# Values projected ahead of the share products, three banks for the transposes, one bank for the sums over heads

## The chip, the cores and the metric

One core of a Trainium2 chip runs the whole program. The metric is device time in microseconds (us) of one execution. PE is the matmul engine (TensorE), PEld its weight loads, DVE the vector engine, ACT the scalar engine, POOL is GpSimd, SP issues the transfers.

## The reference, cut to what matters

Tokens of 4 batches of 512 positions are embedded in 128 features. Then come a causal attention (layer 0, 8 heads of 128), a small modulated feed-forward network, a second attention without a mask (layer 1, 8 heads of 64) and a mixture of 64 experts of which 42 are used.

```
q, k, v = x Wq, x Wk, x Wv            # per head h
p       = softmax(q k^T)              # 512 x 512 for each batch and head
y       = sum over h of (p v) Wu[h]   # = p (x Wv Wu), by head
h       = h + y
```

The kernel folds the matrices of a head beforehand: M = Wq^T Wk (for the scores x M x^T) and N = Wv Wu (for the output). So a head computes y += p x N, and the product of three can be taken as (p x) N or as p (x N).

## The kernel before, in words

Everything is kept transposed, features on the partitions, 512 tokens in a row, and each operand of a matmul is split in a high and a low part of type fp32r, so each product is three matmuls (lines 177 to 179). PSUM has eight banks of 128 x 512.

The attention of both layers is one pipeline over 64 heads n (layer 0 is n 0 to 31, layer 1 is 32 to 63, eight heads to a batch). A head has four query chunks k = 0 to 3 of 128. In layer 0 the order of chunks is 3, 2, 1, 0 and only what the mask lets through is computed (512, 384, 256, 128 columns); layer 1 has 512 columns everywhere. Step n of each engine's program works on several heads at once, in an order written out by hand:

- PE (line 1422): `scores(n, 0)`, `scores(n, 1)`, `mix(n-2, 0)`, `turn(n-1, 0)`, `mix(n-2, 1)`, `turn(n-1, 1)`, `query(n+1)`, `scores(n, 2)`, side work "a", `mix` and `turn` of chunk 2, `scores(n, 3)`, side work "b", `mix` and `turn` of chunk 3, `project(n-3)`, side work "c". PE takes its instructions in this order: where one waits, all behind it wait.
- `query` puts x M in bank 0; ACT (line 611) and DVE (line 1011) split it. `scores` (lines 1368 to 1375) goes to banks 1 and 2 in turn and waits for the exp of two chunks before. DVE takes the maximum (line 1021, `top`), ACT the exp (line 621, `exps`), DVE the reciprocal of the sum (line 1034, `over`), POOL (line 401) scales chunks 0 to 2 and DVE (line 1073) chunk 3.
- `turn` (line 1390) transposes the shares p into banks 3 and 4 in turn, and waits until its bank was read, which is `pt_lo` of the transpose two earlier. ACT (line 630) and DVE (line 1028, `part`) split them. DVE does part 3 of head m two steps later than its scores, between `top(0)` and `top(1)`.
- `mix` (line 1406) adds x times the shares in bank 6 over the four chunks. Its left operand are the batch's tokens turned around (XTB): `tokens` transposes them on PE in bank 5 once for each batch (line 1190), and ACT (line 500) and DVE (line 825) split them. When the four chunks are done, ACT (line 650) and DVE (line 1068) split the 128 x 512 result, and the next head's mix waits for that.
- `project` (line 1417) multiplies it by N and sums the eight heads of a batch in bank 7. DVE adds bank 7 to the residual (line 1044) in step 8b + 3, the fourth step of the next batch; the first `project` of the next batch, at the end of that step, waits for it.

The side work is that of other batches: layer norms (mean, variance, spread), the feed-forward network of a batch (steps f = 1 to 16 after `start_of`), and the router. It goes through bank 5. In f = 6 to 8 DVE mixes the weights of the network, eight instructions of 1029 columns for each batch (line 882, `modulate`), three to a step, at places "a", "b" and "c". In step f = 6 of the router DVE has three `drop`s (lines 933 and 937), at "a", "b" and "c", each of four maxima and four replacements. On DVE the side work "a" stands ahead of `top(2)` and "b" ahead of `top(3)`.

`heads` (lines 1205, 1206) forms the folded matrices of layer 1, two heads at a time, over those of layer 0. After the last head comes the router of the last batch and then a loop over the experts, from 760 us to the end, which the change doesn't touch; POOL starts to split expert weights when the last sum over heads is done.

## Time and profile before

| | us |
|---|---|
| median of 3 runs | 1449.93 (1449.64 to 1452.02) |
| the profiled execution's own time | 1452.95 |
| its span | 1451.1 |
| first scores, step 0 | 47.7 |
| first scores of step 32 (layer 1) | 329.3 |
| last product of step 64 ends | 693.6 |
| expert loop under way | 760 |

Steps are counted by the first matmul of `scores(n, 0)` (line 1368). Lines 177 to 179 are those of the helper that issues the three matmuls of a product, so they have many callers; which caller it is, is told by the order of the step. In a table of stretches the columns are: stretch, length, busy us and count of PE, PEld, DVE, ACT and POOL, granted clock of PE (1.00 is 2.4 GHz), busy share of the DMA engines, GB/s. In a timeline the columns are start, duration, engine, line, operation, tiles, sizes, count, and in brackets the engine's idle time ahead of it with what ended that.

### The profile page before, as it was taken

What the parts mean: (1) busy time and instruction counts of PE and PEld (TensorE: products, weight loads), DVE (VectorE), ACT (ScalarE), POOL (GpSimd) and SP (SyncE); (2) the same over time, 40 slices, a digit from 0 to 9 for tenths busy, and PEclk for the clock granted to TensorE, in tenths of its full rate; (3) what the DMA queues carried; (4) which work ended last, traced back from release to release, by engine and by line L of the source; (5) the groups of instructions that cost most, each with busy time, mean ns of one, the idle gap of its engine ahead of it and who ended that gap; (6) DMA issues with size and microseconds to landing.
All of it is one profiled execution on the core that took longest, in us unless ns stands there. A gap on an engine that the chain in (4) does not pass through costs nothing.

```text
span 1451.1 us, 20133 instructions
## 1 busy us (share of the span) xinstructions
PE 1369.7 (94%) x6566; PEld 1096.4 (76%) x6566; DVE 1236.8 (85%) x1816; ACT 1005.3 (69%) x1603; POOL 629.8 (43%) x684
## 2 busy tenths in 40 slices
PE   5899889898998999999699999999999999999998
PEld 4688767676776877777468888888888888888886
DVE  5677867868888787888579999999999999999998
ACT  5666555565755766766457777777777777777776
POOL 0333334553444534324315554554455455544550
PEclk9899989999999999999789999999999999999999
DMA  5200000000000000000023223332332233223231
GB/s 174 84 1 1 1 0 1 1 8 11 22 1 8 2 1 1 1 1 1 1 92 133 109 108 126 127 108 108 130 123 108 108 134 119 108 109 138 115 137 58
DMA packets 22715, 95.16 MB, mean 66 GB/s; under 512 B 3008, under 2 KB 4544, under 8 KB 14272
## 3 DMA queue, kind: packets, MB, share of 16 engines
q1 hardware_dynamic: 22656, 94.42, 17.8%
q8 instruction: 32, 0.52, 0.1%
q14 instruction: 27, 0.22, 0.1%
HBM read 92.83 MB, written 1.57 MB: 65 GB/s over the span
## 4 chain that ended last, share of the span: by engine, by line
PE 79%; DVE 12%; ACT 5%; issue 2%; POOL 1%; DMA 0%; DVEq 0%; ACTq 0%
PE banks L177 21%; PE banks L178 21%; PE banks L179 21%; PE banks L1390 5%; DVE arena_f L882 3%; PE banks L1372 3%; PE banks L1368 2%; PE banks L1375 2%; DVE small L1021 2%; ACT arena_f L621 2%; DVE arena_f32r L1028 1%; ACT arena_f32r L630 1%; PE banks L1218 1%; PE banks L1225 1%; DVE arena_f32r L1011 1%
## 5 line engine op out<-in xcount | busy, mean ns | idle before, releaser
L1100 DVE TENSOR_TENSOR arena_f<-arena_f 128x1024 f32<-128x1024 f32 x256 | 351.9, 1375 | 29.4 <-DMA arena_f<-comb 13.8
L1096 DVE TENSOR_TENSOR arena_f32r<-arena_f,arena_f32r 128x1024 fp32r<-128x1024 f32 x256 | 345.9, 1351 | 15.2 <-ACT arena_f32r L671 14.2
L177 PE MATMUL banks<-arena_f32r 128*128 128x512 f32 (+3 forms) x848 | 347.8, 410 | 5.3 <-DVE arena_f32r L1068 4.2
L695 ACT ACTIVATE arena_f<-banks,arena_f 128x1024 f32<-128x1024 f32 x252 | 281.8, 1118 | 82.1 <-PE banks L179 82.1
L179 PE MATMUL banks<-arena_f32r 128*128 128x512 f32 (+3 forms) x848 | 328.7, 388 | 0.0
L178 PE MATMUL banks<-arena_f32r 128*128 128x512 f32 (+3 forms) x848 | 328.7, 388 | 0.0
L671 ACT ACTIVATE arena_f32r<-arena_f 128x1024 fp32r<-128x1024 f32 x256 | 272.8, 1066 | 77.6 <-PE banks L179 75.8
L416 POOL TENSOR_TENSOR arena_f32r<-arena_f,constants 128x256 fp32r<-128x256 f32 x128 | 169.3, 1322 | 349.0 <-DMA arena_f<-in_ew 303.3
L401 POOL TENSOR_TENSOR arena_f<-arena_f,small 128x512 f32<-128x512 f32 (+2 forms) x192 | 181.4, 959 | 304.8 <-DVE small L1034 304.8
L621 ACT ACTIVATE arena_f<-banks,small 128x512 f32<-128x512 f32 (+3 forms) x256 | 155.4, 607 | 144.2 <-DVE small L1021 140.2
L177 PE MATMUL banks<-normed_hi,arena_f32r 128*128 128x512 f32 x596 | 244.8, 411 | 6.0 <-ACT arena_f L676 6.0
L179 PE MATMUL banks<-normed_hi,arena_f32r 128*128 128x512 f32 x596 | 238.5, 400 | 0.0
L178 PE MATMUL banks<-normed_lo,arena_f32r 128*128 128x512 f32 x596 | 238.3, 400 | 0.0
L419 POOL TENSOR_TENSOR arena_f32r<-arena_f,arena_f32r 128x256 fp32r<-128x256 f32 x128 | 190.4, 1487 | 10.0
L177 PEld LDWEIGHTS banks<-arena_f32r 128*128 128x128 f32 x848 | 163.3, 193 | 41.1 <-DVE arena_f32r L1068 5.4
L1028 DVE TENSOR_TENSOR arena_f32r<-banks,arena_f32r 128x512 fp32r<-128x512 f32 (+3 forms) x256 | 150.4, 587 | 47.3 <-ACT arena_f32r L630 42.9
L178 PEld LDWEIGHTS banks<-arena_f32r 128*128 128x128 f32 x848 | 163.0, 192 | 32.0 <-issue 3.6
L179 PEld LDWEIGHTS banks<-arena_f32r 128*128 128x128 f32 x848 | 162.0, 191 | 32.3
L630 ACT ACTIVATE arena_f32r<-banks 128x512 fp32r<-128x512 f32 (+3 forms) x256 | 131.5, 514 | 56.8 <-PE banks L1390 55.5
L1021 DVE TENSOR_REDUCE small<-banks 128x1 f32<-128x512 f32 (+3 forms) x256 | 149.2, 583 | 12.1 <-PE banks L1375 11.7
L1390 PE MATMUL banks<-constants,arena_f 128*128 128x128 f32 x832 | 139.5, 283 | 13.0 <-DVE arena_f32r L1028 11.9
L1390 PEld LDWEIGHTS banks<-constants,arena_f 128*128 128x128 f32 x832 | 106.7, 145 | 43.4 <-issue 17.3
(181 smaller groups left out, 1667.9 us busy)
## 6 DMA issues: line engine op xcount, KB each, us to landing
arena_f<-comb SPq DMA_DIRECT2D x63, 1024.0 KB, 4.8
arena_f<-in_ew SPq DMA_DIRECT2D x64, 257.0 KB, 2.7
arena_f<-in_ffn SPq DMA_DIRECT2D x1, 4630.5 KB, 14.1
arena_f<-in_a SPq DMA_DIRECT2D x1, 2048.0 KB, 11.0
arena_f<-in_tok SPq DMA_DIRECT2D x1, 1024.0 KB, 5.1
arena_f<-in_a SPq DMA_DIRECT2D x4, 256.0 KB, 7.6
out<-residual SPq DMA_DIRECT2D x2, 512.0 KB, 2.6
comb<-arena_f SPq DMA_DIRECT2D x1, 512.0 KB, 4.3
```

The costliest lines, as they stand in the source:

```text
L177: pe.matmul(o, w_hi, x_hi, start=start, stop=False, **kw)
L178: pe.matmul(o, w_hi, x_lo, start=False, stop=False, **kw)
L179: return pe.matmul(o, w_lo, x_hi, start=False, stop=stop, **kw)
L401: P.tensor_tensor(PB[i][:, k, 0:w], PB[i][:, k, 0:w], RDEN[:, 4 * i + k:4 * i + k + 1].to_broadcast([128, w]), ALU.mult)\
L419: P.tensor_tensor(WLO[i][:, c], WRAW[i][:, c], WHI[i][:, c].bitcast(F32), ALU.subtract)\
L621: A(PB[i][:, k, 0:w], bank(SBANK[k])[:, 0:w], ACT.Exp, bias=NMAX[:, 4 * i + k:4 * i + k + 1], accum_out=DEN[:, 4 * i + k:4 * i + k + 1]).t ...
L671: A(HHI[k % 2], HG[k % 4], ACT.Copy).then_inc(s["hh"], 1)
L695: g = A(HG[k % 4], bank(4 + 2 * (k % 2), 2), ACT.Gelu, bias=WRAW[i][:, 512 + k // 2:513 + k // 2])
L1021: V.tensor_reduce(NMAX[:, 4 * i + k:4 * i + k + 1], bank(SBANK[k])[:, 0:w], AX.X, ALU.max, negate=True).then_inc(s["nmax"], 1)
L1096: V.tensor_tensor(HLO[k % 2], HG[k % 4], HHI[k % 2].bitcast(F32), ALU.subtract).then_inc(s["hl"], 1)
L1100: V.tensor_tensor(HG[k % 4], HG[k % 4], CB[i][:, 1024 * (k % 2):1024 * (k % 2) + 1024], ALU.mult)\
L1390: ins = pe.transpose(bank(3 + k % 2)[:, 128 * c:128 * (c + 1)], PB[m % 2][:, ORDER[l].index(c), 128 * j:128 * (j + 1)], ident)
```

## The change

- `project`, `tokens`, XTB, OHI and OLO are gone. A new operation `values(n)` puts x N in bank 0: for a pair of heads p = n // 2 it takes half of the 512 tokens in step n (two blocks of 128 tokens), so that heads 2p and 2p + 1 are ready after step 2p + 1. The tokens are the stationary operand and the matrices of both heads (256 columns) the moving one: six matmuls of 256 columns. ACT and DVE split the result to UHI and ULO.
- `values(n)` stands on PE between `scores(n, 3)` and side work "b"; it waits until `query(n+1)` was read from bank 0, and `query(n+1)` waits for the split of `values(n-1)`.
- `mix` now multiplies values by shares and adds in bank 7 over chunks and over all eight heads. The residual's sum is taken in step 8b + 2 on DVE, and the first `mix` of the next batch, early on PE in the same step, waits for it.
- Bank 6 is free, and `turn` goes round banks 3, 4 and 6, waiting for the transpose three earlier.
- On DVE `top(2)` stands ahead of side work "a" and `top(3)` ahead of "b". All side work starts one step earlier, `heads` two to one steps earlier.
- PE's loop has 66 steps in place of 67.

```
-        XTB = [ra(1024 * i, 1024) for i in range(2)]
-        OHI = [ra(15360 + 1024 * i, 512) for i in range(2)]
-        OLO = [ra(15872 + 1024 * i, 512) for i in range(2)]
+        UHI = [ra(0, 1024), ra(15360, 1024)]
+        ULO = [ra(1024, 1024), ra(16384, 1024)]
...
+        def value_half(n):
+            return 1 - n % 2 if layer(n) == 0 else n % 2
+        def y_bank(b):
+            return bank(7)
+        def turn_bank(m, k):
+            return bank((3, 4, 6)[(4 * m + k) % 3])
...
-        HEADS = {0: (30, "b"), 1: (32, "b"), 2: (33, "a"), 3: (34, "c")}
+        HEADS = {0: (28, "a"), 1: (29, "b"), 2: (31, "b"), 3: (33, "b")}
         def start_of(b):
-            return H * (b + 1) + 2
+            return H * (b + 1) + 1
...
-            pool.wait_ge(s["y_mm"], 2 * B)
+            pool.wait_ge(s["av"], 4 * NH)
...
ACT:
+            def values(n):
+                p, z = n // 2, value_half(n)
+                act.wait_ge(s["u_mm"], n + 1)
+                if p >= 2:
+                    act.wait_ge(s["av"], 8 * p - 8)
+                A(UHI[p % 2][:, 512 * z:512 * (z + 1)], bank(0), ACT.Copy).then_inc(s["u_hi"], 1)
...
-                if third:
-                    p = n - 2
-                    act.wait_ge(s["av"], 4 * p + 4)
-                    A(OHI[p % 2], bank(6), ACT.Copy).then_inc(s["o_hi"], 1)
                 if first:
+                    values(n)
                     exps(3)
...
DVE:
-                if n % H == 3 and n > H:
+                if n % H == 2 and n > H:
                     b = batch(n) - 1
-                    dve.wait_ge(s["y_mm"], b + 1)
+                    dve.wait_ge(s["av"], 4 * H * (b + 1))
...
-                beside(n, "a")
                 if first:
                     top(2)
+                beside(n, "a")
                 if second:
                     part(n - 1, 2)
                 if first:
                     over(2, 3)
+                    top(3)
                 beside(n, "b")
                 if first:
-                    top(3)
-                if third:
-                    p = n - 2
-                    dve.wait_ge(s["o_hi"], p + 1)
-                    V.tensor_tensor(OLO[p % 2], bank(6), OHI[p % 2].bitcast(F32), ALU.subtract).then_inc(s["o_lo"], 1)
-                if first:
+                    values(n)
                     over(3, 4)
...
PE:
-                if n:
+                if n == 1:
                     pe.wait_ge(s["q_lo"], n)
+                if n > 1:
+                    pe.wait_ge(s["u_lo"], n - 1)
...
-                if 4 * m + k >= 2:
-                    pe.wait_ge(s["pt_lo"], 4 * m + k - 1)
+                if 4 * m + k >= 3:
+                    pe.wait_ge(s["pt_lo"], 4 * m + k - 2)
...
+                if m % 2 == 0 and k % 2 == 0:
+                    pe.wait_ge(s["u_lo"], 2 * p + 1 + k // 2)
+                if g == 0 and k == 0 and b >= 1:
+                    pe.wait_ge(s["y_add"], b - 1 + 1)
+                v = slice(256 * j + 128 * (m % 2), 256 * j + 128 * (m % 2) + 128)
                 pe.wait_ge(s["pt_lo"], 4 * m + k + 1)
+                three(pe, y_bank(b)[:, at:512], UHI[p % 2][:, v], ULO[p % 2][:, v], PTHI[k][:, at:512], PTLO[k][:, at:512],
+                      (g, k) == (0, 0), (g, k) == (H - 1, 3), skip_group_check=True).then_inc(s["av"], 1)
...
+            def values(n):
+                p, z, b = n // 2, value_half(n), chunk(n)
+                g = 2 * (p % (H // 2))
+                if n + 1 < NH:
+                    pe.wait_ge(s["q_lo"], n + 2)
+                w_hi, w_lo = MNH[:, g:g + 2, 2, :], MNH[:, g:g + 2, 3, :]
+                for i in range(2):
+                    at = 512 * b + 128 * (2 * z + i)
+                    o = bank(0)[:, 256 * i:256 * (i + 1)].rearrange("p (h c) -> p h c", h=2)
+                    ins = three(pe, o, XHI[:, at:at + 128], XLO[:, at:at + 128], w_hi, w_lo, True, True)
+                ins.then_inc(s["u_mm"], 1)
```

## Rows read from the trace of the kernel before

**Rows 1.** Page, busy time by engine: us, share of span, instructions.

```profile
PE 1369.7 (94%) x6566; PEld 1096.4 (76%) x6566; DVE 1236.8 (85%) x1816; ACT 1005.3 (69%) x1603; POOL 629.8 (43%) x684
```

**Rows 2.** Busy us (count) by stretch: PE, PEld, DVE, ACT, POOL, clock, DMA.

```profile
47.70:691.90 644.20, 598.12 (x3277) 479.04 (x3278) 515.54 (x1133) 404.43 (x1016) 264.10 (x408) 0.96 0.01 4
163.20:208.10 44.90, 37.30 (x188) 29.18 (x186) 35.54 (x71) 22.02 (x60) 13.91 (x14) 0.85 0.00 1
246.50:289.70 43.20, 35.90 (x200) 28.28 (x200) 36.67 (x76) 22.94 (x63) 19.99 (x28) 0.92 0.00 1
329.30:382.40 53.10, 44.43 (x228) 34.05 (x227) 46.09 (x82) 29.02 (x69) 20.83 (x28) 0.97 0.08 23
426.70:476.50 49.80, 43.72 (x206) 33.37 (x206) 44.42 (x75) 28.16 (x62) 21.16 (x28) 0.93 0.02 6
521.40:550.20 28.80, 24.63 (x114) 18.75 (x113) 24.09 (x80) 16.83 (x42) 9.22 (x19) 0.88 0.00 1
607.00:631.00 24.00, 20.70 (x102) 16.00 (x100) 20.80 (x72) 15.54 (x41) 7.15 (x7) 0.93 0.00 0
```

**Rows 3.** Waits of PE, 47.7 to 691.9: sum us, times, longest.

```profile
PE banks L1368 <- ACT arena_f L621: 23.7, 23, 2.8
PE banks L1390 <- DVE arena_f32r L1028: 11.9, 12, 1.7
PE banks L1225 <- ACT arena_f L512: 3.0, 5, 0.8
```

**Rows 4.** Timeline of PE, step 10: start, us, instruction.

```profile
117.42 0.40 PE L1368 MATMUL banks<-normed_hi,arena_f32r 128*128 128x512 f32 x1
...
118.90 0.22 PE L177 MATMUL banks<-arena_f32r 128*128 128x128 f32 x1
...
119.44 0.28 PE L178 MATMUL banks<-arena_f32r 128*128 128x256 f32 x1
119.56 0.28 PE L179 MATMUL banks<-arena_f32r 128*128 128x256 f32 x1
...
120.37 0.40 PE L178 MATMUL banks<-normed_lo,arena_f32r 128*128 128x512 f32 x1
120.60 0.40 PE L179 MATMUL banks<-normed_hi,arena_f32r 128*128 128x512 f32 x1
...
122.53 0.44 PE L177 MATMUL banks<-arena_f32r 128*128 128x512 f32 x1
...
124.41 0.39 PE L1368 MATMUL banks<-normed_hi,arena_f32r 128*128 128x512 f32 x1
```

**Rows 5.** Timeline of DVE, step 10.

```profile
118.45 0.69 DVE L1021 TENSOR_REDUCE small<-banks 128x1 f32<-128x512 f32 x1 [0.25 <-PE banks L1375]
119.06 0.68 DVE L1028 TENSOR_TENSOR arena_f32r<-banks,arena_f32r 128x512 fp32r<-128x512 f32 x1
...
121.70 0.69 DVE L1011 TENSOR_TENSOR arena_f32r<-banks,arena_f32r 128x512 fp32r<-128x512 f32 x1
```

**Rows 6.** Groups by line and form: total us, mean ns, idle before.

```profile
L882 DVE SCALAR_TENSOR_TENSOR arena_f<-arena_f,small 128x1029 f32<-128x1029 f32 x32 | 44.4, 1388 | 0.1
...
L1044 DVE TENSOR_TENSOR residual<-banks,residual 128x512 f32<-128x512 f32 x8 | 5.5, 683 | 1.1 <-PE banks L179 1.1
```

**Rows 7.** Timeline of all engines, 171 to 194 us.

```profile
176.35 0.41 PE L1390 MATMUL banks<-constants,arena_f 128*128 128x128 f32 x2 [1.66 <-DVE arena_f32r L1028]
...
178.78 1.79 DVE L882 SCALAR_TENSOR_TENSOR arena_f<-arena_f,small 128x1029 f32<-128x1029 f32 x1
...
181.65 0.46 PE L1368 MATMUL banks<-normed_hi,arena_f32r 128*128 128x512 f32 x1 [0.61 <-ACT arena_f L621]
```

**Rows 8.** Timeline of PE, transposes of the tokens in step 5.

```profile
85.94 0.60 PE L1190 MATMUL banks<-constants,normed 128*128 128x128 f32 x4
86.29 0.42 PE L177 MATMUL banks<-arena_f32r 128*128 128x384 f32 x1
```

**Rows 9.** Timeline of PE, first product of step 65.

```profile
695.83 0.56 PE L177 MATMUL banks<-arena_f32r 128*128 128x512 f32 x1 [2.22 <-DVE arena_f32r L1068]
```

More of the change, by code:

```diff
@@ L221, in vocabulary_tower @@
                   "turned": (7, "b"), "first": (7, "c")}
-        HEADS = {0: (30, "b"), 1: (32, "b"), 2: (33, "a"), 3: (34, "c")}
+        HEADS = {0: (28, "a"), 1: (29, "b"), 2: (31, "b"), 3: (33, "b")}
         def start_of(b):
-            return H * (b + 1) + 2
-        PLACES = [((H * bb - 3, "a"), ("tokens", bb)) for bb in range(2 * B)]
-        PLACES += [(HEADS[p], ("heads", p)) for p in HEADS]
+            return H * (b + 1) + 1
+        PLACES = [(HEADS[p], ("heads", p)) for p in HEADS]
         for b_ in range(B):
@@ L495, in first_norm @@
                     A(bchunk(XHI, c), bchunk(XN, c), ACT.Copy).then_inc(s["x_hi0"], 1)
-            def tokens(bb):
-                act.wait_ge(s["side_mm"], until("tokens", bb))
-                A(XTB[bb % 2][:, 0:512], bank(5), ACT.Copy).then_inc(s["xtb_hi"], 1)
             def heads(p):
@@ L566, in beside @@
             def beside(n, at):
-                for bb in range(1, 2 * B):
-                    if (n, at) == (H * bb - 3, "a"):
-                        tokens(bb)
                 for p in HEADS:
@@ L613, in step @@
             def step(n):
-                first, second, third = n < NH, 1 <= n <= NH, 2 <= n <= NH + 1
+                first, second = n < NH, 1 <= n <= NH
                 m = n - 1
@@ L658, in _ @@
             A(SM[:, 146:147], EPS, ACT.Exp)
-            tokens(0)
             query(0)
-            for n in range(NH + 2):
+            for n in range(NH + 1):
                 step(n)
@@ L950, in beside @@
             def beside(n, at):
-                for bb in range(1, 2 * B):
-                    if (n, at) == (H * bb - 3, "a"):
-                        tokens(bb)
                 for p in HEADS:
@@ L1007, in beside @@
                         share(b)
+            def values(n):
+                p, z = n // 2, value_half(n)
+                half = slice(512 * z, 512 * (z + 1))
+                dve.wait_ge(s["u_hi"], n + 1)
+                V.tensor_tensor(ULO[p % 2][:, half], bank(0), UHI[p % 2][:, half].bitcast(F32), ALU.subtract)\
+                    .then_inc(s["u_lo"], 1)
             def query(n):
@@ L1184, in own @@
                 return side_bank(kind, b)
-            def tokens(bb):
-                o = own("tokens", bb)
-                for j in range(4):
-                    ins = pe.transpose(o[:, 128 * j:128 * (j + 1)],
-                                       XN[:, 512 * (bb % B) + 128 * j:512 * (bb % B) + 128 * (j + 1)], ident)
-                ins.then_inc(s["side_mm"], 1)
             def heads(p):
@@ L1292, in beside @@
             def beside(n, at):
-                for bb in range(1, 2 * B):
-                    if (n, at) == (H * bb - 3, "a"):
-                        tokens(bb)
                 for p in HEADS:
@@ L1398, in mix @@
                 at = first_query(l, j)
-                x = XTB[batch(m) % 2]
-                if k == 0:
-                    if m % H == 0:
-                        pe.wait_ge(s["side_read"], until("tokens", batch(m)))
-                    if m:
-                        pe.wait_ge(s["o_lo"], m)
-                pe.wait_ge(s["pt_lo"], 4 * m + k + 1)
-                three(pe, bank(6)[:, at:512], x[:, 128 * j:128 * (j + 1)], x[:, 512 + 128 * j:512 + 128 * (j + 1)],
-                      PTHI[k][:, at:512], PTLO[k][:, at:512], k == 0, k == 3, skip_group_check=True)\
-                    .then_inc(s["av"], 1)
@@ L1410, in project @@
-            def project(p):
-                g, bb = p % H, batch(p)
-                pe.wait_ge(s["o_lo"], p + 1)
-                if g == 0 and bb:
-                    pe.wait_ge(s["y_add"], bb)
-                w = MNH[:, g]
-                ins = three(pe, bank(7), w[:, 2, :], w[:, 3, :], OHI[p % 2], OLO[p % 2], g == 0, g == H - 1,
-                            skip_group_check=True)
-                if g == H - 1:
-                    ins.then_inc(s["y_mm"], 1)
+                p, g, b = m // 2, m % H, batch(m)
@@ L1422, in step @@
             def step(n):
-                first, second, third, fourth = n < NH, 1 <= n <= NH, 2 <= n <= NH + 1, n >= 3
+                first, second, third = n < NH, 1 <= n <= NH, 2 <= n <= NH + 1
                 if first:
@@ L1427, in step @@
                     scores(n, 1)
-                for k in range(2):
-                    if third:
-                        mix(n - 2, k)
-                    if second:
-                        turn(n - 1, k)
+                if third:
+                    mix(n - 2, 0)
+                if second:
+                    turn(n - 1, 0)
+                if third:
+                    mix(n - 2, 1)
+                if second:
+                    turn(n - 1, 1)
                 if n + 1 < NH:
@@ L1443, in step @@
                     scores(n, 3)
+                    values(n)
                 beside(n, "b")
@@ L1455, in _ @@
             pe.wait_ge(s["ln_out"], NC)
-            tokens(0)
             query(0)
-            for n in range(NH + 3):
+            for n in range(NH + 2):
                 step(n)
```

32 lines of the change are left out of this document (14 added, 18 removed).

## The prediction, made before the change was built or run

> **What bounds the kernel now.** I read the busy shares first, then the stretches, then PE's waits, then single steps. PE is busy 94% of the span [rows 1], and from the first scores to the last mixes (47.7 to 691.9 us) it is busy 598.1 of 644.2 us [rows 2]. The expert loop behind it isn't touched, so all of the gain has to come from some 46 us of PE's idle time here, from time at the lower clock (the granted clock averages 0.96 in this stretch), and from work taken away. A quiet step leaves nothing: step 10 runs from 117.42 to 124.41, 6.99 us, without a wait of PE [rows 4]. PE's named waits are for the exp ahead of scores, 23.7 us, and for the low part of a transpose ahead of the next one, 11.9 us [rows 3]. They sit where DVE has side work. The six crowded stretches of rows 2 (four with the weight mixing, two with the router's drops) last 44.9 + 43.2 + 53.1 + 49.8 + 28.8 + 24.0 = 243.8 us, and DVE is busy 207.6 of them, 85%, against 80% over the whole attention. There DVE and its chains set the pace, not PE. So the change helps only as far as it shortens DVE's chains, lets PE run ahead of them, or takes work from quiet steps.
>
> **The exchange of work.** `project` was three matmuls of 512 columns, `values` is six of 256. Start to start, one of 512 takes 120.60 - 120.37 = 0.23 us and one of 256 takes 119.56 - 119.44 = 0.12 us [rows 4]: 0.70 against 0.70 us a step. ACT and DVE evict 128 x 512 each in both. I take 0; the bounds are 0 and, from 6 x 0.12 - 3 x 0.23 = 0.03 us, 2 us over 64 steps.
>
> The Trainium skill (TensorE: Matmul & The Clock Gate, "The mechanism") says that a weight load overlaps a matmul in flight only when their row groups differ. By it the three extra loads of a step wouldn't hide; at the 107 ns that the page's formula gives for 128 columns that is an estimate of 20 us over 64 steps. This trace doesn't agree: 0.12 us start to start at 256 columns holds the load too.
>
> **Tokens go.** In step 5 the four transposes take 86.29 - 85.94 = 0.35 us of PE [rows 8], and the product behind them starts about 0.09 us slower. All seven inside the pipeline stand in steps where PE is not waiting: 7 x 0.44 = 3.1 us. The first, ahead of `query(0)`, also holds up ACT and DVE by an eviction: 1.0 us. Together -4.1 us; bounds -2 and -6.
>
> **The sum over heads in one bank: a new wait.** In a batch's third step PE does two scores and then wants bank 7, at 118.90 in step 10 [rows 4]. DVE does `top(0)` from 118.45 and part 3 from 119.06 [rows 5], so the residual's sum could start at 119.66 and, at 0.683 us [rows 6], end at 120.35. PE waits 1.45 us, and everything of the step is queued behind it. Before, the same sum had the whole step to finish. It comes seven times. Three are quiet (steps 10, 50, 58): 4.4 us. Four (18, 26, 34, 42) follow the weight mixing, where PE waits for DVE at this point already, as in 176.35, 1.66 us for a transpose's low part [rows 7]; there I count 0.7 each, 2.8 us. Together +7.2 us. Bounds: 3 if DVE's lag hides the four and part of the rest; 15 if DVE's lag is added, because one mixing instruction is 1.39 us [rows 6], and 7 x 1.45 + 4 x 1.2 is 15.
>
> **Three banks and the maxima ahead of the side work.** The waits of a second transpose for part 3 of the head before (12 waits, 11.9 us) go, since three banks ask for one transpose earlier. What is late next is the scores: they need the exp, which needs DVE's maximum. Before, a mixing instruction of 1.79 us at 178.78 stood ahead of `top(2)`, and PE's scores waited until 181.65 [rows 7]; now `top(2)` and `top(3)` go first. But DVE has the same instructions to do, and where it is the bound PE's waits only move. What can be won is DVE's idle time in the six stretches, 243.8 - 207.6 = 36.2 us [rows 2], and the lead that PE has when a stretch ends. That lead is mostly taken back by the new wait on bank 7, which ties PE to DVE in the step behind the mixing. DVE's wait for its own exp in each step stays. So I take 0.35 us in each of the 20 crowded steps, -7 us. Bounds: 0 and -32 (PE's 23.7 + 11.9 us of waits, less some 3 that stand outside the stretches).
>
> **Values stand ahead of side work "b".** The variance matmuls come 0.7 us later, and ACT's squares, for which they waited 3.0 us in 5 waits [rows 3], are then ready: -1.5 us, bounds 0 and -3. The new wait of `values` for the split of the query costs nothing in the quiet step: it would issue at 122.53 [rows 4] and DVE ends its part at 122.39 [rows 5]. The cover is thin, 0.14 us. Where DVE is late, in the crowded steps, PE will wait there in place of waiting at the next scores. Behind `values` on PE stand side work "b" and the last `mix` and `turn` of the step; ACT's `exps(3)` stands behind its split of the values, as it stood behind that of the mixed tokens. If the cover were gone in quiet steps, 0.1 us in each of 64 would be 6 us; I leave that to the range. In steps 0 to 2 `values` is new work for PE, 2 us, but PE waits for DVE's chain there; DVE's added split costs at most 0.7 us, which I leave in the range.
>
> **The end.** At 695.83 PE had waited 2.22 us for the low part of the mixed tokens, which stood behind three drops of the router [rows 9], and its first matmul took 0.56 us where 0.44 is usual [rows 4], the lower clock. Now neither exists, and there is one step less. But the drops move into step 63, which is full. I take -2 us; bounds +2 and -6. POOL's start on the expert weights hangs on the same point and moves with it.
>
> Sum: -4.1 + 7.2 - 7 - 1.5 - 2 = -7.4 us. The profiled execution took 1452.95 us (span 1451.1), so 1445.5 by its own account; the median of the runs is 3.0 lower, 1449.93, which gives **1442.5 us**.
>
> **Rivals.**
> - *The waits really go, and the clock stays up.* The crowded stretches have granted clocks of 0.85 to 0.97 [rows 2]. If the maxima put first win 24 us of the 36.2, and the end 4, the sum is -4.1 + 7.2 - 24 - 1.5 - 4 = -26, about 1424. For it: scores waits are the largest item. Against it: DVE's load in these steps is unchanged.
> - *Waits only move.* DVE is the bound, nothing is won there, and bank 7 costs its full 10.2: -4.1 + 10.2 - 1.5 - 2 = +2.6, with the start's 0.7 about 1452; with half of it about 1450. No change that can be measured.
> - *Bank 7 holds PE behind a late DVE, slower.* One mechanism: the first mix of a batch waits for a DVE that comes out of the mixing behind by more than an instruction. The price is 15 us, with nothing won in the crowded steps: -4.1 + 15 - 1.5 - 2 = +7.4, 1457. With nothing won in the crowded steps it makes the kernel measurably slower from 1.5 us a wait on, with my 7 us won from 2.5 us.
> - *Weight loads don't hide.* A load's own row is 1096.4 / 6566 = 0.167 us [rows 1]; 192 more of them in the open are 32 us: 1474. Rows 4 speak against it. The page of the Trainium skill named above would have it so.
> - *It removes no work* beyond the tokens: that is so, and is already in the sum.
>
> **How the numbers follow.** Forecast as worked out (1435 to 1448) 0.49; the big gain 0.17; waits only move 0.17; bank 7 slower 0.15; weight loads 0.02. A measurement of this kernel can tell about 0.2%, 2.9 us, from no change, so "faster" is under 1447.0 and "slower" over 1452.8. Faster: most of the forecast (0.46) and the big gain, 0.63. Same: the rest of the forecast, most of "waits only move", 0.20. Slower: 0.17. The range reaches from the middle of the big gain to the slower case, 1427 to 1456; the likeliest case alone is 1435 to 1448.
>
> **What would show it.** PE's rows after: the transposes no longer wait for the low part of an earlier one; a wait of the first mix in steps 10, 50 and 58 for DVE's sum, near 1.45 us; value matmuls 0.12 us apart; DVE's busy time in the attention lower by 5.5 us (the eight splits of the tokens) and not more; the crowded steps a little shorter with DVE's idle time in them down from 36 us; no wait of 2.2 us at the end. The prediction is wrong if the bank 7 waits are over 2 us each, if a wait for the query's split shows up in every step, or if PE's scores waits fall by more than 20 us and the stretches shorten with them.

## The result, and the profile after

The changed kernel takes 1444.84 us (median of 5 runs, 1443.32 to 1447.25), the kernel before 1452.02 (median of 5 runs, the three on record and two more): 0.9957 of it, 95% interval 0.9941 to 0.9972. That is -7.2 us by the medians and -6.2 by the ratio; the forecast was -7.4, from 1449.93 to 1442.5. The total came out near. The two largest terms that it was added up from did not, and they erred in opposite directions, so that the total fits is luck. The profiled execution has a span of 1442.6 us.

The page, busy time by engine, against [rows 1]:

```profile
PE 1356.6 (94%) x6726; PEld 1099.3 (76%) x6726; DVE 1227.8 (85%) x1808; ACT 1004.6 (70%) x1595; POOL 629.2 (44%) x684
```

DVE lost 9.0 us of work: 5.5 for the eight splits of the tokens, as forecast, and 2.9 more in one small instruction of the layer norms (L850), whose 15 executions in the attention took 237 ns each for 433. There are 160 more matmuls (192 more for `values` than for `project`, 32 transposes of tokens fewer), but PE's busy time is down by 13.1 us.

The stretches of the attention, to be laid against [rows 2]: first scores to the last part of step 63, then four stretches with the weight mixing and two with the drops, each one step earlier than before. Columns: stretch, length, busy us (count) of PE, PEld, DVE, ACT, POOL, granted clock, DMA share, GB/s.

```profile
45.80:684.00 638.20, 588.49 (x3430) 483.94 (x3430) 506.81 (x1148) 404.32 (x1010) 261.81 (x408) 0.97 0.01 4
154.33:197.97 43.64, 33.76 (x199) 27.16 (x198) 35.16 (x71) 22.38 (x60) 13.00 (x14) 0.92 0.00 1
234.56:279.89 45.33, 35.62 (x213) 28.73 (x212) 37.23 (x76) 23.13 (x62) 18.68 (x28) 0.92 0.00 1
318.87:370.05 51.18, 43.67 (x229) 35.12 (x229) 42.40 (x80) 27.53 (x66) 19.52 (x28) 0.90 0.05 16
413.91:465.83 51.92, 44.05 (x221) 34.13 (x221) 44.05 (x76) 28.16 (x62) 21.16 (x28) 0.93 0.02 6
509.38:534.20 24.82, 21.57 (x124) 16.87 (x121) 21.80 (x77) 14.56 (x35) 8.57 (x18) 1.00 0.00 1
593.43:615.43 22.00, 19.77 (x110) 15.21 (x107) 19.78 (x71) 14.55 (x35) 6.57 (x7) 1.00 0.00 1
```

The six last 238.9 us, where those of before lasted 243.8: 4.9 less. DVE's idle time in them is 238.9 - 200.4 = 38.5 us, where it was 36.2. The prediction expected it to go down; it did not.

The waits of PE, 46 to 684 us (sum us, times, longest), to be laid against [rows 3]. "L176 <- issue" is the first matmul of `mix` where it waits for bank 7: the profile names no releaser for it, but all seven stand at the head of that product, in steps 10, 18, 26, 34, 42, 50 and 58.

```profile
PE banks L1363 <- ACT arena_f L631: 19.9, 18, 2.6
PE banks L176 <- issue: 16.2, 7, 2.9
PE banks L176 <- DVE arena_f32r L1016: 4.7, 12, 0.8
```

The transposes no longer wait for the low part of an earlier one (11.9 us before), and the scores' waits fell from 23.7 to 19.9. In their place stand 16.2 us at bank 7, where the prediction wrote 7.2, and 4.7 us of `values` waiting for the split of the query. Two waits of a transpose for which the view names no releaser are new as well, 1.43 us in step 33 and 1.05 in step 41. The transpose of step 33 starts at 342.83, just after DVE's product of chunk 3 (L1045), which stands behind a mixing instruction, has ended at 342.73. Steps without side work are as long as before: 6.98 us in layer 0, and 8.76 for 8.83 in layer 1.

PE in step 50, a step without mixing or drops, with the wait at bank 7 (start, duration, engine, line, operation, tiles, sizes, count, idle time ahead and what ended it):

```profile
542.93 0.48 PE L1363 MATMUL banks<-normed_hi,arena_f32r 128*128 128x512 f32 x1
...
544.17 0.40 PE L1370 MATMUL banks<-normed_hi,arena_f32r 128*128 128x512 f32 x1
546.42 0.47 PE L176 MATMUL banks<-arena_f32r 128*128 128x512 f32 x1 [1.84 <-issue]
...
547.89 0.63 PE L177 MATMUL banks<-arena_f32r 128*128 128x512 f32 x1
548.32 0.63 PE L178 MATMUL banks<-arena_f32r 128*128 128x512 f32 x1
...
550.88 0.56 PE L1363 MATMUL banks<-normed_hi,arena_f32r 128*128 128x512 f32 x1
...
556.19 0.48 PE L1363 MATMUL banks<-normed_hi,arena_f32r 128*128 128x512 f32 x1
```

DVE in the same step:

```profile
543.75 0.77 DVE L1045 TENSOR_SCALAR arena_f<-arena_f,small 128x512 f32<-128x512 f32 x1
544.44 0.68 DVE L1026 TENSOR_REDUCE small<-banks 128x1 f32<-128x512 f32 x1
545.04 0.67 DVE L1033 TENSOR_TENSOR arena_f32r<-banks,arena_f32r 128x512 fp32r<-128x512 f32 x1
545.64 0.67 DVE L1056 TENSOR_TENSOR residual<-banks,residual 128x512 f32<-128x512 f32 x1
...
548.45 0.69 DVE L1033 TENSOR_TENSOR arena_f32r<-banks,arena_f32r 128x512 fp32r<-128x512 f32 x1 [1.54 <-ACT arena_f32r L640]
```

PE is ready for bank 7 at 544.6 and gets it at 546.42, when the residual's sum (L1056) is done. PE stands for 1.84 us. DVE, which has run dry, then stands for 1.54 us until a transpose and its split exist. And from 547.6 to about 551 PE runs at the lower clock: 0.43 us from start to start (547.89, 548.32), where 0.23 is usual. Step 50 took 556.19 - 542.93 = 13.26 us. The drop of the clock does not always come with this wait, as an experiment below shows.

After the weight mixing the wait is longer. DVE in steps 17 and 18; the first score of step 18 was at 181.4:

```profile
184.15 0.69 DVE L1011 TENSOR_TENSOR arena_f32r<-banks,arena_f32r 128x512 fp32r<-128x512 f32 x1 [0.88 <-ACT arena_f32r L617]
...
185.15 1.22 DVE L887 TENSOR_TENSOR arena_f32r<-arena_f,arena_f32r 128x1024 fp32r<-128x1024 f32 x1
186.28 0.68 DVE L1026 TENSOR_REDUCE small<-banks 128x1 f32<-128x512 f32 x1
186.88 0.68 DVE L1033 TENSOR_TENSOR arena_f32r<-banks,arena_f32r 128x512 fp32r<-128x512 f32 x1
187.48 0.68 DVE L1056 TENSOR_TENSOR residual<-banks,residual 128x512 f32<-128x512 f32 x1
```

L887, the split of the mixed weights, stands ahead of `top(0)`, part 3 and the sum, so PE waited 2.83 us. DVE's lag is added here, as the prediction's upper bound had it. The seven waits are 1.38, 1.84 and 1.56 us in steps 10, 50 and 58, and 2.83, 2.83, 2.87 and 2.84 in steps 18, 26, 34 and 42.

The end: the mixed tokens and their split are gone, but the drops of step 63 are now waited for inside the step, and the last sum is waited for as well.

```profile
684.48 1.08 PE L1385 MATMUL banks<-constants,arena_f 128*128 128x128 f32 x4 [2.21 <-issue]
...
690.66 0.60 PE L1278 MATMUL banks<-constants,arena_f 128*64 128x128 f32 x4 [1.75 <-DVE arena_f L948]
...
696.47 1.10 PE L1214 MATMUL banks<-residual,constants 128*128 128x512 f32 x2 [0.88 <-DVE residual L1056]
```

From the first score of step 63 (672.82) to the end of the last sum (696.32) it takes 23.5 us; before, from 677.27 to 704.01, 26.7.

### The profile page after: what moved, and what is told of

Read it like the earlier page. It is cut to its first block, busy times and chain, and to the rows that moved or that the text cites. A ratio compares the mean times of both kernels' runs of the same rounds, so it can differ in the third digit from the quotient of the medians.

```text
span 1442.6 us, 20488 instructions
## 1 busy us (share of the span) xinstructions
PE 1356.6 (94%) x6726; PEld 1099.3 (76%) x6726; DVE 1227.8 (85%) x1808; ACT 1004.6 (70%) x1595; POOL 629.2 (44%) x684
## 4 chain that ended last, share of the span: by engine, by line
PE 80%; DVE 12%; ACT 4%; issue 3%; POOL 0%; DMA 0%; DVEq 0%; ACTq 0%; POOLq 0%
PE banks L176 21%; PE banks L177 21%; PE banks L178 21%; PE banks L1385 5%; DVE arena_f L882 3%; PE banks L1367 3%; PE banks L1363 2%; PE banks L1370 2%; DVE small L1026 2%; DVE arena_f32r L1033 1%; ACT arena_f32r L640 1%; DVE arena_f32r L1016 1%; ACT arena_f L631 1%; PE banks L1214 1%; DVE arena_f32r L1011 1%
## 5 line engine op out<-in xcount | busy, mean ns | idle before, releaser
L176 PE MATMUL banks<-arena_f32r 128*128 128x512 f32 (+3 forms) x784 | 314.7, 401 | 17.3 <-issue 16.2
L411 POOL TENSOR_TENSOR arena_f<-arena_f,small 128x512 f32<-128x512 f32 (+2 forms) x192 | 176.6, 935 | 316.8 <-DVE small L1039 316.8
L178 PE MATMUL banks<-arena_f32r 128*128 128x512 f32 (+3 forms) x784 | 302.2, 385 | 0.0
L177 PE MATMUL banks<-arena_f32r 128*128 128x512 f32 (+3 forms) x784 | 301.8, 385 | 0.0
L176 PE MATMUL banks<-normed_hi,arena_f32r 128*128 128x512 f32 x596 | 246.3, 413 | 7.4 <-ACT arena_f L682 6.0
L176 PEld LDWEIGHTS banks<-arena_f32r 128*128 128x128 f32 x784 | 150.0, 191 | 53.1 <-issue 22.3
L177 PEld LDWEIGHTS banks<-arena_f32r 128*128 128x128 f32 x784 | 149.6, 191 | 31.2 <-issue 3.6
L178 PEld LDWEIGHTS banks<-arena_f32r 128*128 128x128 f32 x784 | 149.0, 190 | 29.1
L1026 DVE TENSOR_REDUCE small<-banks 128x1 f32<-128x512 f32 (+3 forms) x256 | 148.5, 580 | 11.8 <-PE banks L1370 11.4
L176 PEld LDWEIGHTS banks<-normed_hi,arena_f32r 128*128 128x128 f32 x596 | 114.2, 192 | 31.3 <-ACT arena_f L682 6.8
```

Source lines behind the costliest of these rows:

```text
L176: pe.matmul(o, w_hi, x_hi, start=start, stop=False, **kw)
L177: pe.matmul(o, w_hi, x_lo, start=False, stop=False, **kw)
L178: return pe.matmul(o, w_lo, x_hi, start=False, stop=stop, **kw)
L411: P.tensor_tensor(PB[i][:, k, 0:w], PB[i][:, k, 0:w], RDEN[:, 4 * i + k:4 * i + k + 1].to_broadcast([128, w]), ALU.mult)\
L1026: V.tensor_reduce(NMAX[:, 4 * i + k:4 * i + k + 1], bank(SBANK[k])[:, 0:w], AX.X, ALU.max, negate=True).then_inc(s["nmax"], 1)
```

## The experiments

Theory A: the wait at bank 7 costs far more than the 7.2 us written for it, and what it takes back hides gains of the same size, above all from the maxima put first. Its rival, theory B: the terms are as predicted, each some us. Later came theory C: DVE is so busy in the crowded steps that its load, not its order, sets their length. Ratios are to the kernel before, with 95% intervals; 0.001 is 1.45 us, and the changed kernel itself stands at 0.9957. A granted clock given as a mean is that of all executions of a kernel, where the changed kernel has 0.976.

**The sum first on DVE.** The changed kernel, with the residual's sum moved from behind `top(0)` and part 3 to ahead of them.

```
+                if n % H == 2 and n > H:
+                    ...
+                    V.tensor_tensor(bchunk(HT, b % B), y_bank(b), bchunk(HT, b % B), ALU.add).then_inc(s["y_add"], 1)
                 if first:
                     top(0)
                 if third:
                     part(n - 2, 3)
```

> The changed kernel with one edit: DVE takes the sum of a batch (bank 7 into the residual) ahead of top(0) and part 3 in step 8b + 2, not behind them. Theory A (the wait of the first mix for bank 7 is on the path, 16.2 us over seven places in the trace of the changed kernel: 1.38, 2.83, 2.83, 2.87, 2.84, 1.84, 1.56): the sum ends about 1.28 us (one maximum and one split) earlier relative to the scores, so the seven waits fall by 7 x 1.3 = 9 us to some 7, and the time falls by 6 to 9 us against the changed kernel, to a ratio of 0.990 to 0.992 to the kernel before. Theory B (DVE is the bound, PE's waits only move): the waits fall by the same but the time by under 2 us, ratio 0.995 to 0.997, since DVE has the same work in the same steps.

Measured: 1433.13 us, 0.9867 [0.9849, 0.9886], by the ratios 13 us faster than the changed kernel, for a sum moved up two places. PE in step 50:

```profile
537.13 0.48 PE L1363 MATMUL banks<-normed_hi,arena_f32r 128*128 128x512 f32 x1
...
538.38 0.40 PE L1370 MATMUL banks<-normed_hi,arena_f32r 128*128 128x512 f32 x1
539.41 0.47 PE L176 MATMUL banks<-arena_f32r 128*128 128x512 f32 x1 [0.64 <-issue]
```

Step 50 as a stretch, first in the changed kernel, then here (columns as in the table of stretches above):

```profile
542.90:556.20 13.30, 11.46 (x55) 8.85 (x53) 8.93 (x17) 6.99 (x16) 4.42 (x5) 0.87 0.00 1
```

```profile
537.10:547.60 10.50, 9.86 (x54) 7.64 (x53) 8.88 (x17) 6.87 (x16) 4.41 (x5) 1.00 0.01 2
```

The wait is 0.64 us, 1.20 shorter, and the granted clock stays at 1.00, where it averaged 0.87. DVE and ACT do the same work, and PE's busy time is down by 1.6 us. The step took 10.50 us, 2.76 less than 13.26. Only part of that is the wait's own. In the two versions below that leave bank 7 as it is and change something else, two banks for the transposes and the maxima back, the same wait stands in step 50 (1.84 and 1.83 us) and the clock stays at 1.00; the step then takes 11.7 us. With two banks for the transposes:

```profile
548.80 0.47 PE L176 MATMUL banks<-arena_f32r 128*128 128x512 f32 x1 [1.84 <-issue]
```

```profile
545.30:557.00 11.70, 9.86 (x54) 7.64 (x53) 8.87 (x17) 6.88 (x16) 4.41 (x5) 1.00 0.01 2
```

So 1.2 us less wait is worth 1.2 us at the same clock, and the 1.6 us more are those of the lower clock. Step 58 says the same, with the clock at 1.00 in both: 11.42 us with a wait of 1.56, 10.22 with 0.36. Over the attention:

```profile
PE banks L1363 <- ACT arena_f L631: 19.9, 19, 2.6
PE banks L176 <- issue: 6.6, 6, 1.7
```

9.6 us of waits went at bank 7, and none came at the scores. Between the two profiled executions the span is 11.3 us shorter. The mean granted clock is 0.9794 for 0.9756; the difference, taken of 1440 us, is an estimated 5 us of the 13.

**Two banks for the sums.** The sum over heads alternates between banks 7 and 6, and the transposes fall back to banks 3 and 4.

```
         def y_bank(b):
-            return bank(7)
+            return bank(7 - b % 2)
         def turn_bank(m, k):
-            return bank((3, 4, 6)[(4 * m + k) % 3])
+            return bank(3 + k % 2)
...
-                if g == 0 and k == 0 and b >= 1:
-                    pe.wait_ge(s["y_add"], b - 1 + 1)
+                if g == 0 and k == 0 and b >= 2:
+                    pe.wait_ge(s["y_add"], b - 1)
```

> The changed kernel with the sums over heads in banks 7 and 6 in turn by batch, so that the first mix of a batch waits only for the sum of two batches before; the transposes go back to banks 3 and 4 with the wait for the transpose two earlier. Theory A: the 16.2 us of bank 7 waits are gone; what comes back is the wait of a transpose for the low part of an earlier one, 11.9 us before the change, but only where DVE is late. Net gain 4 to 10 us against the changed kernel, ratio 0.989 to 0.993. Theory B (waits only move): ratio 0.995 to 0.997. If the third bank of the transposes is what won the time: slower than the changed kernel, ratio about 1.000.

Measured: 1431.56 us, 0.9848 [0.9821, 0.9875], the fastest version of this study. The bank 7 wait is gone, and step 50 takes 9.60 us, against 11.70 with the wait of 1.84 at the same clock. Single executions differ with the clock: the one of 1423.44 us had a mean of 0.985, the one of 1436.02 had 0.974. The transposes' waits are back:

```profile
PE banks L1385 <- DVE arena_f32r L1033: 22.3, 16, 3.3
PE banks L1363 <- ACT arena_f L631: 6.1, 10, 2.2
```

**Two banks for the transposes, one for the sums.** Only the transposes' half of that edit.

> The changed kernel with the transposes in banks 3 and 4 only (wait for the transpose two earlier); bank 7 as changed. It takes the third bank away alone. If the 11.9 us of waits that it removed were on the path: 5 to 10 us slower than the changed kernel, ratio 0.999 to 1.003. If they only move to the next wait (scores for an exp, or bank 7), as I hold: within 2 us, ratio 0.995 to 0.997, with waits of line 1385 for line 1033 back in the crowded steps and the waits for bank 7 smaller by about as much.

Measured: 1448.04 us, 0.9972 [0.9961, 0.9983]; 0.15% slower than the changed kernel, some 2 us, with intervals that overlap. The view of waits says why it is so little:

```profile
PE banks L1385 <- DVE arena_f32r L1033: 18.0, 12, 3.3
PE banks L176 <- issue: 15.7, 7, 2.8
PE banks L1363 <- ACT arena_f L631: 7.1, 10, 2.1
```

18.0 + 7.1 = 25.1 us, where the changed kernel has 19.9 in the scores' waits alone. The third bank lets PE pass a transpose only to wait at the next scores. This run is also the partner of the one before it: they differ in the second bank for the sums alone, 0.9972 to 0.9848, or 18 us (14 to 22) for the whole of the wait at bank 7, which is 15.7 us here. Some 5 of the 18 are clock, by the means of 0.979 and 0.975.

**The sum later.** For the price of a us: the sum behind `top(1)`, 0.6 us later.

> The changed kernel with the sum of a batch behind top(1) on DVE in place of ahead of it: the wait of the first mix for bank 7 grows by one maximum, 0.6 us start to start, in each of seven steps, with DVE's load unchanged. Theory A (each of these waits is on the path): 4 to 5 us slower than the changed kernel, ratio 0.9985 to 0.9995. Theory B (DVE's load decides): no change, 0.9955 to 0.9965.

Measured: 1450.75 us, 1.0001 [0.9991, 1.0010], 0.44% or 6 us slower than the changed kernel, for 7 x 0.6 = 4.2 us. The waits at bank 7 sum to 19.9 us, 3.7 more. The mean granted clock is 0.972 for 0.976.

```profile
PE banks L176 <- issue: 19.9, 7, 3.5
```

**The maxima back.** The changed kernel with DVE's old order: "a" ahead of `top(2)`, "b" ahead of `top(3)`.

```
-                if first:
-                    top(2)
                 beside(n, "a")
+                if first:
+                    top(2)
...
                     over(2, 3)
-                    top(3)
                 beside(n, "b")
                 if first:
+                    top(3)
```

> The changed kernel with DVE's order of before in this: side work a ahead of top(2), side work b ahead of top(3). It takes the maxima put first away alone. If the order is what won in the crowded steps: 5 to 10 us slower than the changed kernel, ratio 0.999 to 1.003, with more waits of scores for the exp. If DVE's load is all that counts: within 2 us, ratio 0.995 to 0.997.

Measured: 1460.72 us, 1.0061 [1.0049, 1.0074], 15 us slower than the changed kernel.

```profile
PE banks L1363 <- ACT arena_f L631: 29.6, 31, 2.8
```

The scores' waits are 9.7 us more, in 31 places for 18. The mean granted clock is 0.9707 for 0.9756, in the same way an estimated 7 us of the 15.

**The maxima first, alone.** The kernel before with that one edit.

> The kernel before with one edit of the change: DVE takes top(2) ahead of side work a and top(3) ahead of side work b. Putting the old order back into the changed kernel cost 1.04% (ratio 1.0061 against 0.9957), 15 us. If the order is worth as much by itself: ratio 0.988 to 0.992. If it is worth this much only together with the rest (scores that are ready earlier meet a transpose that waits for part 3 of the head before, in two banks, and an exp of chunk 3 behind the split of the mixed tokens): ratio 0.994 to 1.000.

Measured: 1438.42 us, 0.9912 [0.9899, 0.9924], 13 us faster. This part alone gives more than the whole change. The mean granted clock, 0.978 for 0.977, has little part in it. In the profile the scores' waits fall from 23.7 to 9.2 us and those of the transposes rise from 11.9 to 19.6. The third mixing stretch, to be laid against its row in [rows 2]:

```profile
330.23:379.23 49.00, 42.95 (x228) 32.79 (x226) 45.28 (x82) 28.61 (x68) 20.17 (x28) 1.00 0.08 25
```

DVE does 45.3 us of work in 49.0 us, for 46.1 in 53.1. Over the six crowded stretches its idle time is 30.6 us, where it was 36.2.

**Without the turned tokens.** The kernel before, turning and splitting the tokens of the first batch only and using them for all batches, so it leaves out seven of the eight turnings.

> The kernel before with the tokens turned around once, for the first batch, and not for the seven others, whose mixes take the first batch's tokens (this part of the computation is left out). It measures what the transposes and their two splits cost: 7 x 0.44 = 3.1 us by the prediction, ratio 0.998. If they are hidden: 1.000. If their evictions cost as well: 7 us, 0.995.

Measured: 1448.78 us, 0.9988 [0.9978, 0.9998]. Some 1.7 us, from 0.3 to 3.2. Step 5 of the changed kernel is 6.97 us for 7.44, 0.47 less, as predicted. In the profile of this run the seven steps with a turning are 2.6 us shorter together: 5, 13, 37, 45 and 53 by 0.47, 0.82, 0.41, 0.44 and 0.45, while 21 and 29 keep their 11.26. The 3.1 us of the prediction lie within the interval.

**Side work one step later,** as it was before:

```
         def start_of(b):
-            return H * (b + 1) + 1
+            return H * (b + 1) + 2
```

> The changed kernel with all side work of the batches one step later, as it was before (ACT's loop one step longer for it), so that the wait for bank 7 in step 8b + 2 falls in f = 8 of the weight mixing and not behind it. If the step earlier only shortens the end (drops in step 63 and not 64, 3.2 us from the first scores of step 63 to the last sum): 2 to 4 us slower than the changed kernel, ratio 0.998 to 0.9995. If a bank 7 wait in f = 8 is longer still: 5 to 8 us slower, 0.999 to 1.002. If the place doesn't matter: 0.9955 to 0.9965.

Measured: 1447.78 us, 0.9975 [0.9963, 0.9987], 0.18% slower than the changed kernel, with intervals that overlap. With the mixing then in step 18 too, the wait at bank 7 grows to 4.7 us at its longest:

```profile
PE banks L176 <- issue: 20.2, 7, 4.7
```

That is 4.0 us more, but in the profiles it is not where this version loses. From the first scores to the end of the last sum it takes 649.9 us (46.50 to 696.35), the changed kernel 650.5 (45.78 to 696.32). The scores' waits are 13.4 us for 19.9. The 3.2 us by which its span is longer stand behind the last sum, where the router of the last batch, a step later too, comes ahead of the loop over the experts.

**Is it DVE's load?** On top of the sum put first, the product of chunk 3 goes from DVE to POOL.

```
-                for k in range(3):
+                for k in range(4):
                     w = seen(l, ORDER[l][k])
...
                     over(3, 4)
-                    last_product()
...
```

PE's waits for the products follow.

> The batch sum first on DVE (ratio 0.987 by itself), and the product of chunk 3 moved from DVE to POOL: DVE loses 32 products of 0.55 us and 32 of 0.31 us, 0.43 us a step, and POOL gains about 1.0 and 0.4 us in their place. Theory A, where DVE sets the pace (the crowded steps) every us off it comes back: 20 x 0.43 = 8.6 us, so about 1424, ratio 0.981. Theory B, the product of chunk 3 becomes the last of POOL's chain and ends some 0.5 to 1 us later than on DVE, so the transpose that needs it waits even in quiet steps, which nothing else makes longer: a quiet step would show more than 6.98 us (layer 0) or 8.76 us (layer 1), the ratio 0.99 or more. Theory C, neither: 0.987 again.

Measured: 1433.13 us, 0.9871 [0.9856, 0.9886], the same as without it (0.9867). The page:

```profile
PE 1357.3 (95%) x6726; PEld 1101.2 (77%) x6726; DVE 1211.1 (85%) x1744; ACT 1005.0 (70%) x1595; POOL 682.9 (48%) x748
```

DVE is busy 17.6 us less than with the sum first alone (1228.7), and the time didn't move. In the waits a new one stands:

```profile
PE banks L1362 <- ACT arena_f L631: 18.9, 16, 2.3
PE banks L1382 <- POOL arena_f L411: 9.1, 6, 3.1
```

That is theory B of its expectation, but in six steps only, and not in quiet ones. The longest, 3.1 us, is in step 63; that of step 33, 2.5 us, stands behind a product of POOL that took 2.01 us where 1.04 is usual. So the 8.6 us of its theory A did not come as a whole. Some steps are shorter (18: 14.33 us for 15.30; 50: 9.71 for 10.50), others longer (33: 15.49 for 13.16), and part of that is the clock: 0.88 for 0.78 in step 18, 0.78 for 1.00 in step 33. How much a lighter DVE would give without POOL's delay wasn't tried.

**Is it the order alone?** Part 2 of the shares goes ahead of side work "a" too, with the sum first and then with two banks for the sums.

```
                 if first:
                     top(2)
-                beside(n, "a")
                 if second:
                     part(n - 1, 2)
+                beside(n, "a")
```

> The batch sum first on DVE, and part 2 of the shares ahead of side work a as well. If the order on DVE ahead of a mixing instruction is what pays, as with the maxima: mix 2 and the transpose behind it are released 1.4 us earlier in the 12 mixing steps, where part of it is already covered, so some 5 us, ratio 0.983 to 0.984. If PE's lead in those steps is used up by the scores' waits alone, nothing: 0.987. If side work a, now later, delays the chain of the mixing, up to 0.990.

> Two banks for the sums over heads, two for the transposes, and part 2 of the shares ahead of side work a. Two banks alone gave 0.985, with 22.3 us of PE's waits for the low part of an earlier transpose; part 2 earlier is what a transpose in two banks waits for. If these waits set the crowded steps, 8 us go: 0.979 to 0.980. If they only stand for DVE's load, 0.985 again.

Measured: 1450.44 us, 0.9991 [0.9982, 1.0000], and 1455.54 us, 1.0024 [1.0014, 1.0033]. The second was expected faster or the same, the first at most up to 0.990; by the ratios they are 18 and 25 us slower than without the edit. DVE in step 28 of the first:

```profile
295.01 0.41 DVE L1026 TENSOR_REDUCE small<-banks 128x1 f32<-128x256 f32 x1
296.62 0.56 DVE L1033 TENSOR_TENSOR arena_f32r<-banks,arena_f32r 128x384 fp32r<-128x384 f32 x1 [1.20 <-ACT arena_f32r L640]
297.10 0.41 DVE L833 SCALAR_TENSOR_TENSOR arena_f32r<-banks,arena_f32r 128x256 fp32r<-128x256 f32 x1
```

Part 2 needs a transpose and ACT's split, which come only 1.2 us after `top(2)`. The side work (L833 and what follows) filled that gap; now DVE stands, and the side work, and what waits for it, comes late. DVE's idle time ahead of the parts over the whole kernel, with the sum first alone and with this edit (a group of the page: line, engine, operation, sizes, count, busy us, mean ns, idle us before, what ended it):

```profile
L1033 DVE TENSOR_TENSOR arena_f32r<-banks,arena_f32r 128x512 fp32r<-128x512 f32 (+3 forms) x256 | 150.3, 587 | 55.6 <-ACT arena_f32r L640 50.9
```

```profile
L1033 DVE TENSOR_TENSOR arena_f32r<-banks,arena_f32r 128x512 fp32r<-128x512 f32 (+3 forms) x256 | 150.4, 588 | 72.4 <-ACT arena_f32r L640 67.9
```

16.8 us more, which is nearly the 18 us lost. A maximum is different: its input, the scores, is mostly there when its turn comes. DVE's idle time ahead of all 256 maxima is 13.2 us with the sum first, ahead of the 256 parts 55.6.

**The rest of the change.** The changed kernel with the sum first and the maxima back.

> The changed kernel without two of its parts: the batch sum goes first on DVE (bank 7's wait mostly gone), and DVE's old order of maxima and side work is back. What is left of the change: values for projections, no turned tokens, three transpose banks, the earlier side work, the shorter end. If the effects add up, 1.0043 x 0.9908 x 0.9957 = 0.9967 of the kernel before times what chance there is: 0.9970, some 4 us faster, of which the tokens are 1.7. If bank 7's wait and the maxima pay for the same thing (PE late behind the mixing), most of the loss comes back when either is undone, and the ratio is 1.000 or more.

Measured: 1451.31 us, 0.9995 [0.9985, 1.0006]. So what is left of the change without the maxima first, and with most of bank 7's wait gone, shows nothing that can be measured: tokens, third bank, early side work and shorter end, less the 7.1 us of waits at bank 7 that this version still has. The effects don't quite add: 0.9970 would have been the sum. (The expectation's product has a slip; its factors should be 1.0104 for the maxima and 0.9910 for the sum, and with them it is 0.9970.) Putting the maxima first gives 0.88% in the kernel before, 1.04% in the changed one, and 1.28% with the sum first as well. That a wait that PE is spared is worth more where it doesn't meet another right behind would fit this; no run shows it.

**What the clock has in it.** In the profiled executions, from the first scores of step 0 to those of step 63, and the part of it with PE at its lower level, 1.2 GHz, summed from the traces' clock records:

| | us | at the lower level | mean clock of all executions |
|---|---|---|---|
| kernel before | 629.5 | 47.7 | 0.975 to 0.977 |
| changed kernel | 627.0 | 37.5 | 0.976 |
| sum first | 616.2 | 32.3 | 0.979 |
| two banks for the sums | 612.9 | 32.4 | 0.979 |
| sum later | 631.4 | 42.1 | 0.972 |
| maxima back | 639.6 | 52.0 | 0.971 |
| kernel before, maxima first | 620.1 | 41.6 | 0.978 |

In step 50, 3.4 us at the lower level cost 1.6 us. At that price, an estimate, the clock has 7 of the 12.6 us by which "maxima back" is longer than the changed kernel here, and 2 of the 10.8 us of "sum first" (5 of its 13 by the means over all executions). A version with longer waits mostly has more time at the lower level too, so an edit's worth is that of the waits and of the clock together, and the clock's part differs from one execution to the next.

## Why the prediction was right, and where it wasn't

- **The exchange of `project` for `values`** at 0: right for the matmuls. The six products stand 0.12 us apart (below), and quiet steps have not grown. The wait of `values` for the query's split, left in the range, came to 4.7 us in 12 places, in crowded steps and in steps 0 to 2, and in no quiet step of the pipeline's middle.
- **Tokens, -4.1:** 0.47 us in step 5, where 0.44 was expected. For all seven the experiment gives 1.7 us (0.3 to 3.2) and its profile 2.6, for 3.1. "All seven stand in steps where PE is not waiting" did not hold for two of them, steps 21 and 29, which kept their length. The start, for which 1.0 us was written, can't be read from single profiles: the first scores stand at 47.73, 47.52 and 46.13 in three profiles of the kernel before and its variants, whose start is the same, and between 45.78 and 47.89 in those of the changed kernel and its variants.
- **Bank 7, +7.2:** the mechanism right, in the places named, and the size less than half of what it is: 16.2 us of waits, and 13 us of time for taking 9.6 of them away. The three quiet ones are 4.8 us, where 4.4 were written. The step that failed is the half wait counted for each of the four behind the mixing: 11.4 us, where 2.8 were written. PE waited for DVE there already, but the same change took away that cover, the transpose's wait, and DVE comes with the split of the weights (1.22 us) still ahead of the sum. The prediction's own sign, "over 2 us each", came true for these four. That a us of wait is a us of time held in steps 50 and 58 at the same clock; what the clock adds had no term.
- **Three banks and the maxima, -7:** mis-sized by more than half, and in the other direction. The maxima first are worth 13 to 15 us, shown from both sides; the third bank about 2, which is not clear of noise. The step that failed is "where DVE is the bound, PE's waits only move", from which 0.35 us a step was taken. With the maxima first DVE does the same work, but ACT and PE get its results sooner, and DVE its next input sooner. Its idle time in the crowded stretches went from 36.2 to 30.6 us where the maxima came first in the kernel before, and from 45.6 to 38.5 in the changed one, by "maxima back". In the change as a whole it went up to 38.5, with four of bank 7's waits in these stretches; with the sum first it is 31.2.
- **Variance, -1.5:** the 3.0 us of waits for ACT's squares are gone, as expected, and 0.4 us for DVE's low part are left; by what that shortens the kernel wasn't tried.
- **The end, -2:** 3.2 us in the profile, with two new waits (2.21 and 1.75 us) that eat part of it. "No wait of 2.2 us at the end" held for the mixed tokens; the one of 2.21 there now is another, for the product that stands on DVE behind the drops of step 63.
- **Side work one step earlier** had no term of its own. Undone it costs 0.18%, 2.6 us, with overlapping intervals, and in the profile the loss stands behind the last sum and not at bank 7.

So the sum hid two errors of some 6 to 11 us that cancelled. Of the rivals, "the waits really go" had the right direction for the maxima and too large a size, 24 us for 13 to 15; "bank 7 holds PE" had the right size for the wait, its 15 us; and both happened at once. The other signs: the scores' waits fell by 3.8 us, not by over 20, and the transposes' waits for a low part are gone. That weight loads don't hide is out: matmuls of `values` stand 0.12 us apart (below) with a load of their own each, and a load takes 1099.3 / 6726 = 0.163 us on average, by the busy times above, and 0.19 in these. The page of the Trainium skill named in the prediction (TensorE: Matmul & The Clock Gate, "The mechanism") would have it so by the sentence on row groups; with that sentence this trace does not agree. The same section also says that a load is pulled ahead when it goes to the background weight buffer, and that the trace fits.

## What to carry to other kernels

When a change lets an engine wait for one result early in a step, look at what stands ahead of the producer in its own queue, and put the producer first: one sum moved up two places gave here twice what the whole change did. Ahead of long side work belongs what others wait for and whose input is already there; what has to wait for input itself belongs behind it. And two large terms of opposite sign deserve an experiment each, even when the total comes out as forecast.

## What the runs showed of the hardware

**The same wait, with and without the lower clock.** PE stood for 1.84 us at the same place of step 50 in the changed kernel and in the version with two banks for the transposes. In the first some 3.4 us at 1.2 GHz followed and the step took 13.26 us, in the second none and it took 11.70; there, and with the sum first, 3.4 us at 1.2 GHz stand in steps 48 and 49 instead, where the changed kernel has none. A wait of 2.45 us there ("sum later") came without a drop too, one of 2.16 in its step 58 with one. So the wait alone does not settle it; what does, no run shows.

**Matmuls of 256 columns hide their weight loads.** `values` in step 50, value products against each other:

```profile
553.56 0.28 PE L176 MATMUL banks<-arena_f32r,normed_hi 128*128 128x256 f32 x1
553.68 0.28 PE L177 MATMUL banks<-arena_f32r,normed_hi 128*128 128x256 f32 x1
553.80 0.28 PE L178 MATMUL banks<-arena_f32r,normed_lo 128*128 128x256 f32 x1
```

**The order of a busy engine's work counted, not only its amount.** The Trainium skill (Perfetto Trace Analysis, "Identifying the Most-Contended Engine") says to find the engine with the highest occupancy and optimize that first. DVE, busy 85% of the span, was worth the attention, and here the runs agree: the same work in another order changed 13 to 18 us. But 17.6 us less of its work changed nothing. That run has 9.1 us of new waits for POOL, so it doesn't show what a lighter DVE is worth by itself.
